# First loads, ternary weights, fetches beside a feed-forward layer, and a token-major root-mean-square layer in a twelve-layer kernel

## The chip, the cores and the metric

The kernel runs on one core of a Trainium2 chip, with its five engines (TensorE or PE, VectorE or DVE, ScalarE or ACT, GpSimd or POOL, SyncE or SP) and the core's 16 DMA engines. The metric is the device time of one execution in microseconds. Three runs of the kernel before took 2623.57 to 2625.31 us, median 2624.46 us.

## The reference, cut to what matters

Twelve layers are added to one residual stream x of 2 x 1024 tokens with 128 features, each on x normalised per token. What the change touches:

```python
x = x + 0.5 * _L0_ffn_ref(_layernorm(x), L0_ffn_W1, ...)     # ffn0a
x = x + _L0_attn_ref(_layernorm(x), L0_attn_Wq, ...)         # the scan over tokens
x = x + 0.5 * _L0_ffn_ref(...)                               # ffn0b
x = x + 0.5 * _L1_ffn_ref(...)                               # 8 experts, one for each token
...
x = x + 0.5 * _L2_ffn_ref(...)                               # ffn2a, and after the attention ffn2b

def _L0_ffn_ref(x, W1, b1, W2, b2):                          # weights become -1, 0 or 1
    h = gelu(x @ ternary(W1).T + b1)                         # 128 -> 512
    return h @ ternary(W2).T + b2                            # 512 -> 128

def _ternary_linear(x, w):                                   # used twice by _L2_ffn_ref, gelu between
    w_t = sign(w) * (abs(w) > 0.5 * mean(abs(w)))
    return (x / (sqrt(mean(x * x, -1)) + 1e-8)) @ w_t.T
```

In `_L2_ffn_ref` the second linear divides each token's 512 gelu values by their root mean square, so one sum of 512 squares is wanted for each token.

## The kernel before, in words

The residual X stays in SBUF as 16 tiles of 128 tokens x 128 features. The program is a row of stages. Each is a block in which every engine has its own list of instructions; engines meet through semaphores inside a block, and at its end all engines, SP too, meet in a barrier (line 54). A stage therefore begins when the slowest engine of the one ahead is done, and SP counts: a block whose SP waits for a transfer ends no earlier than that wait. SP issues nearly all DMAs, in its program's order, on one queue.

At the start come four such stages: `constants` (line 121, POOL), `load_first` (2374: X and 12 small tensors, beside which POOL and DVE build the table `dist`), `blank_rows` (677: POOL clears a tile of 23 x 129 floats a partition, and SP writes it twice to DRAM and waits for both) and `ternary_weights` (230: two weights of 256 KB are loaded, DVE sums their absolute values, PE adds over partitions, DVE makes masks, PE turns them, DVE copies them). Then ln0a, the first of many calls of `normalise`, and ffn0a.

The scan's nine tensors are loaded in a stage of their own behind ln0b (`load`, 2402). The experts' weights are issued by SP in a block of their own behind the scan (`fetch_experts`, 708); `turn_experts` waits for them later. The third pair of layers has its `ternary_weights` ahead of ln2a.

`ffn` (285) works on chunks of 512 tokens with features on partitions. x is split into a high and a low part (ACT, DVE); PE makes p_up (4 blocks of 128 hidden features, two products each); ACT makes gelu into `whole` and copies its high part, DVE makes the low part; PE multiplies both by `down`, and the result is turned back to tokens. With `rms=True` POOL squares `whole` (387), DVE folds four blocks (436), PE adds over partitions (349), DVE copies the mean (449), POOL makes two powers (394 to 397), and DVE scales and adds (412, 416).

## Time and profile before

| | us |
|---|---|
| median of three timed runs | 2624.46 |
| the profiled execution, its own time | 2627.56 |
| its span, first to last instruction | 2625.8 |
| ln0a begins at | 54.90 |
| ffn2a, first to last instruction of the stage | 1189.14 to 1245.51 |
| ffn2b, the same | 2148.28 to 2204.65 |

PE is busy 79% of the span, DVE 64%, ACT 48%, POOL 19%. The page's slices show PE at 1 and 6 tenths in the first two and the DMA engines at 4 tenths in the first; in the 19th slice, where ffn2a lies, PE shows 5 tenths, in the 33rd and 34th, around ffn2b, 7 and 4. A stage is read from the timeline: its first and last instruction, and what stands in brackets behind an instruction that waited (PEq and POOLq are the barrier, seen from an engine's sequencer).

### The profile page before, as it was taken

Reading aid. Unit: us, or ns where it says so; the run is one execution under the profiler, and the core shown is the slowest. Engines: PE = TensorE matmul, PEld = TensorE weight load, DVE = VectorE, ACT = ScalarE, POOL = GpSimd, SP = SyncE. Lnnn points to the kernel's source line nnn. Section 1 sums busy time; section 2 is a strip of 40 time slices with the busy share of each in tenths; the row PEclk is TensorE's granted clock in tenths of the full one; section 3 lists DMA queues with packets and bytes.
Section 4 is the critical chain, followed back from the end, with each engine's and each line's share of the span. In section 5 each row is a group of like instructions: output and inputs, shape, how many; then the busy total and the mean of one; then the engine's idle time right before and its main releaser. Section 6 shows DMA issues by size and latency. Waiting matters only on the chain. (4 is left out here: it accounts for less than half of the span.)

```text
span 2625.8 us, 38157 instructions
## 1 busy us (share of the span) xinstructions
PE 2072.2 (79%) x13491; PEld 1318.6 (50%) x13491; DVE 1683.8 (64%) x3206; ACT 1264.9 (48%) x2383; POOL 506.2 (19%) x510
## 2 busy tenths in 40 slices
PE   1694556278889997555899999999999974996798
PEld 0353434033333332344566666666666642886688
DVE  2575524687778883247677767777777767546645
ACT  0401411136777775113566666666666641443343
POOL 1000134102111111334321222212122214001000
PEclk9897767679999997676899999999999986998799
DMA  4001111211000100110000000000000020000000
GB/s 78 9 0 41 64 45 51 86 34 32 26 26 26 33 19 2 46 42 15 3 7 5 6 6 5 7 5 7 5 6 6 3 85 29 1 1 1 1 1 17
DMA packets 70022, 57.72 MB, mean 22 GB/s; under 512 B 19504, under 2 KB 61424, under 8 KB 69584
## 3 DMA queue, kind: packets, MB, share of 16 engines
...
q8 instruction: 110, 1.80, 0.3%
q14 instruction: 74, 0.60, 0.1%
...
## 5 line engine op out<-in xcount | busy, mean ns | idle before, releaser
L1816 DVE CUSTOM_DVE_ANT_0 mix_h_weights<-mix_h_p_s,mix_h_bias 128x1024 f32<-128x1024 f32 x256 | 312.9, 1222 | 231.5 <-PE mix_h_p_s L1653 181.0
L1347 ACT ACTIVATE mix_a_e<-mix_a_p_e 128x512 f32<-128x512 f32 (+3 forms) x768 | 329.5, 499 | 183.3 <-PE mix_a_p_e L1298 179.5
L1765 ACT ACTIVATE mix_h_weights<-mix_h_weights,mix_h_neg_max 128x1024 f32<-128x1024 f32 x256 | 294.7, 1151 | 89.0 <-DVE mix_h_neg_max L1816 88.6
L1653 PE MATMUL mix_h_p_s<-mix_h_k,mix_h_q 128*128 128x512 f32 x1024 | 332.8, 447 | 3.2 <-POOL mix_h_k L1603 3.2
L1375 DVE TENSOR_REDUCE mix_a_part_max<-mix_a_p_s 128x2 f32<-128x1024 f32 (+1 forms) x256 | 286.4, 1154 | 58.2 <-PE mix_a_p_s L1280 35.4
L1664 PE MATMUL mix_h_p_t<-ident,mix_h_weights 128*128 128x128 f32 x2048 | 265.4, 273 | 0.0
L1653 PEld LDWEIGHTS mix_h_p_s<-mix_h_k,mix_h_q 128*128 128x128 f32 x1024 | 180.9, 190 | 152.5 <-issue 128.8
L1664 PEld LDWEIGHTS mix_h_p_t<-ident,mix_h_weights 128*128 128x128 f32 x2048 | 239.1, 141 | 35.3 <-issue 0.8
L1681 PE MATMUL mix_h_p_y<-mix_h_turned,mix_h_V 128*64 128x512 f32 x1024 | 247.8, 605 | 0.0
L1757 ACT COPY mix_h_turned<-mix_h_p_t 128x512 f32<-128x512 f32 x256 | 149.7, 585 | 170.9 <-PE mix_h_p_t L1664 169.4
L1298 PE MATMUL mix_a_p_e<-mix_a_q,mix_a_k 50*128 50x512 bf16 (+3 forms) x768 | 204.9, 341 | 29.3 <-DMA mix_a_q<-mix_a_max_rows 14.1
L1274 PE MATMUL mix_a_p_s<-mix_a_k,mix_a_q 48*128 48x512 bf16 (+3 forms) x768 | 160.0, 350 | 56.6 <-DMA mix_a_k<-mix_k 41.0
L1595 POOL TENSOR_SCALAR mix_h_bias<-dist 128x1920 f32<-128x1920 f32 x32 | 161.4, 5045 | 112.5 <-DVE mix_h_neg_max L1816 107.5
L1312 PE MATMUL mix_a_p_y<-mix_a_e,mix_V 128*9 128x512 f32 (+3 forms) x1536 | 169.0, 513 | 14.9 <-POOL mix_a_e L1234 13.5
L1825 DVE COPY mix_h_turned<-mix_h_p_t 128x512 f32<-128x512 f32 x256 | 175.8, 687 | 2.0 <-PE mix_h_p_t L1664 2.0
L1298 PEld LDWEIGHTS mix_a_p_e<-mix_a_q,mix_a_k 50*128 50x128 bf16 x768 | 59.9, 95 | 217.6 <-ACT mix_a_e L1347 177.8
L1234 POOL TENSOR_SCALAR_AFFINE_SELECT mix_a_e<-mix_a_e 128x512 f32<-128x512 f32 x128 | 80.8, 634 | 449.4 <-ACT mix_a_e L1347 449.4
L1603 POOL CAST mix_h_k<-mix_h_k 64x512 fp32r<-64x512 f32 x64 | 38.9, 609 | 527.2 <-ACT mix_h_k L1743 527.0
L1681 PEld LDWEIGHTS mix_h_p_y<-mix_h_turned,mix_h_V 128*64 128x64 f32 x1024 | 62.4, 136 | 94.7 <-issue 94.6
L1280 PE MATMUL mix_a_p_s<-mix_masks,mix_halves 64*128 64x128 bf16 x1024 | 90.3, 230 | 0.0
L1274 PEld LDWEIGHTS mix_a_p_s<-mix_a_k,mix_a_q 48*128 48x128 bf16 x768 | 49.1, 97 | 81.9 <-issue 45.2
L1280 PEld LDWEIGHTS mix_a_p_s<-mix_masks,mix_halves 64*128 64x128 bf16 x1024 | 69.5, 102 | 17.9 <-issue 5.0
...
## 6 DMA issues: line engine op xcount, KB each, us to landing
...
```

Of the source, the lines that this page charges most:

```text
L1274: mm = pe.matmul(slot[:, i, at:at + w], q[rows, n, j, g * P:(g + 1) * P], k_[rows, n, j, c * CH:c * CH + w], start=True, stop=False, skip_ ...
L1298: pe.matmul(p_e[at % 3][:, 0:w], k_[rows, n, j // 2, kt * P:(kt + 1) * P], q[rows, n, j // 2, q0:q0 + w], start=True, stop=True).then_inc( ...
L1312: mm = pe.matmul(p_y[32 * j:32 * j + VW, q0 - qc * CH:q0 - qc * CH + w], V[m // QUADS][:, unit + j, kt, :], e[:, (m * NG + n) % 3, j, 0:w] ...
L1347: act.activation(e[:, (m * NG + n) % 3, j % 2 * 2 + j // 2, 0:w], p_e[at % 3][:, 0:w], ACT.Exp).then_inc(e_done, 1)
L1375: ins = dve.tensor_reduce(part_max[:, :, pair, at], slot[:, :, 0:w], AX, ALU.max, negate=True)
L1595: pool.tensor_scalar(bias[u % 2][:, :], dist[:, :], float(np.float32(2.0 ** (-8.0 / (AH - u % AH)))), None, ALU.mult).then_inc(bias_ready, 1)
L1653: mm = pe.matmul(slot[:, keys], q1[u % 2][:, queries], k[u % 2][:, keys], start=(part == 0), stop=stop, skip_group_check=True)
L1664: mm = pe.transpose(p_t[j // TPC][:, j % TPC * P:(j % TPC + 1) * P], weights[g % 3][:, j * P:(j + 1) * P], C.ident[:, :])
L1681: mm = pe.matmul(p_y[half * AD:(half + 1) * AD, :], V[u // HC % 2][:, u % HC, j, :], turned[c][:, j, :], start=(pair == 0), stop=(pair == ...
L1765: act.activation(weights[g % 3][:, :], weights[g % 3][:, :], ACT.Exp, bias=neg_max[:, g % 4:g % 4 + 1], scale=-1.0, accum_out=sums[u % 2][ ...
L1816: dve.tensor_tensor_reduce(weights[g % 3][:, :], p_s[t % 2][:, :], bias[u % 2][:, at:at + SEQ], 1.0, 3.0e38, ALU.add, ALU.min, neg_max[:, ...
L1825: dve.tensor_copy(turned[t // TPC][:, TPC:TPB, at:at + P], p_t[1][:, :].rearrange("p (t a) -> p t a", a=P)).then_inc(t_second, 1)
```

## The change

Five edits. `begin` replaces the four stages at the start by one: SP issues the four ternary weights of both layers (512 KB for each layer), X, the small tensors and then the two writes of blank rows, and waits for the loads but not for the writes; POOL, DVE, PE and ACT make the constants, `dist`, the routing tables and the ternary weights of both layers. `turn_experts` waits for the blank rows. The scan's nine tensors and the experts' weights are issued by SP inside ffn0a's block; the scan's DVE list begins with a wait for its tensors. The `ternary_weights` ahead of ln2a is gone. `ffn_rms` replaces `ffn(rms=True)`: tokens on partitions, tile by tile; gelu of 128 tokens x 512, the sum of squares by ACT's accumulator, PE turns four 128 x 128 blocks, DVE copies them, PE multiplies by `down` in one float32 product instead of a high and a low one, and DVE scales and adds to X in one instruction for each tile.

SP's list around the start, before (moe_a_rows and moe_b_rows are the blank rows in DRAM, ffn_w_raw the first layer's two weights, rows the small tensors):

```order
L2386 DMA rows<-in_L_attn_lmlg_dram 128x128
L2386 DMA rows<-in_L_attn_theta_dram 128x128
L2386 DMA rows<-n_L_attn_last_conv_init_dram 128x128
L2381 UNCONDITIONAL_BRANCH
L701 UNCONDITIONAL_BRANCH
L705 DMA moe_a_rows<-moe_blank_blank 128x23x129
L705 DMA moe_b_rows<-moe_blank_blank 128x23x129
L680 UNCONDITIONAL_BRANCH
L249 UNCONDITIONAL_BRANCH
L251 DMA ffn_w_raw<-in_L_ffn_W_dram 128x4x128
L253 DMA ffn_w_raw<-in_L_ffn_W_dram 128x512
```

The same place now (ffn_Wq to ffn_Wf are the scan's first tensors, issued inside ffn0a):

```order
L248 DMA rows<-in_L_attn_theta_dram 128x128
L248 DMA rows<-n_L_attn_last_conv_init_dram 128x128
L251 DMA moe_a_rows<-ffn_blank 128x23x129
L251 DMA moe_b_rows<-ffn_blank 128x23x129
L232 UNCONDITIONAL_BRANCH
L351 UNCONDITIONAL_BRANCH
L579 DMA ffn_Wq<-in_L_attn_Wq_dram 128x128
L579 DMA ffn_Wk<-in_L_attn_Wk_dram 128x128
L579 DMA ffn_Wv<-in_L_attn_Wv_dram 128x128
L579 DMA ffn_Wf<-in_L_attn_Wf_dram 128x128
```

The weights have moved ahead of the small tensors (four DMAs of begin_raw at the head of the list), the branch that ends the first block now stands right behind the blank rows, and the scan's tensors follow in the next block that has an SP list.

PE's list in ffn2a, before, at the end of the first chunk of 512 tokens:

```order
L323 MATMUL ffn2a_p_up<-ffn2a_xT_high,ffn2_up 128x512
L323 MATMUL ffn2a_p_up<-ffn2a_xT_low,ffn2_up 128x512
L342 MATMUL ffn2a_p_down<-ffn2a_hidden0_high,ffn2_down 128x512
L342 MATMUL ffn2a_p_down<-ffn2a_hidden0_low,ffn2_down 128x512
...
L349 MATMUL ffn2a_p_sq<-ones,ffn2a_folded 128x1 x4
L323 MATMUL ffn2a_p_up<-ffn2a_xT_high,ffn2_up 128x512
L323 MATMUL ffn2a_p_up<-ffn2a_xT_low,ffn2_up 128x512
```

And now, for two tiles of 128 tokens:

```order
L470 MATMUL ffn2a_p_up0<-ffn2_up,ffn2a_xT_high 128x512
L470 MATMUL ffn2a_p_up0<-ffn2_up,ffn2a_xT_low 128x512
L477 MATMUL ffn2a_p_turn1<-ident,ffn2a_whole1 128x128 x4
L485 MATMUL ffn2a_p_out0<-ffn2_down,ffn2a_turned0 128x128 x4
L470 MATMUL ffn2a_p_up1<-ffn2_up,ffn2a_xT_high 128x512
L470 MATMUL ffn2a_p_up1<-ffn2_up,ffn2a_xT_low 128x512
L477 MATMUL ffn2a_p_turn0<-ident,ffn2a_whole2 128x128 x4
L485 MATMUL ffn2a_p_out0<-ffn2_down,ffn2a_turned1 128x128 x4
```

One turn of the new loop holds the up product of a tile, the turning of the tile before it, and the down product of the tile before that; the sums over partitions (p_sq) are gone from PE.

```diff
+def begin(nc, C, I, E, blank, weights, pairs, X):
...
+                def fetch_weights(k):
+                    W1, W2, floor, up, down = weights[k]
+                    sp.dma_start(raw[:, 2 * k, :].rearrange("p (m d) -> p m d", m=MFF),
+                                 W1.rearrange("(m p) d -> p m d", p=P)).then_inc(w_loaded, 16)
+                    sp.dma_start(raw[:, 2 * k + 1, :], W2).then_inc(w_loaded, 16)
+
+                for k in range(len(weights)):
+                    fetch_weights(k)
+                for b in range(BATCH):
+                    sp.dma_start(X[:, b * TPB:(b + 1) * TPB, :], I["L0_attn_x"][b].rearrange("(t p) d -> p t d", p=P)
+                                 ).then_inc(loaded, 16)
+                for dst, src in pairs:
+                    sp.dma_start(dst, src, allow_slow_non_contiguous=True).then_inc(loaded, 16)
+                sp.wait_ge(numbered, 1)
+                for n in "ab":
+                    sp.dma_start(E.rows[n].rearrange("(j p) w -> p j w", p=P), blank[:, :, :]).then_inc(E.blanked, 16)
+                sp.wait_ge(loaded, 16 * (BATCH + len(pairs)))
...
+                chain.step(pool.memset(C.ones[:, :], 1.0))
+                pool.iota(steps[:, :], pattern=[[-1, DIST0 + SEQ]], base=DIST0, channel_multiplier=1).then_inc(stepped, 1)
...
+                pool.memset(blank[:, :, :], 0.0).then_inc(cleared, 1)
+                pool.wait_ge(cleared, 1)
+                pool.iota(blank[:, :, D].bitcast(mybir.dt.int32), pattern=[[P, NSL]], base=TOK, channel_multiplier=1
+                          ).then_inc(numbered, 1)
...
+                dve.wait_ge(stepped, 1)
+                dve.tensor_copy(C.dist[:, :], steps[:, :]).then_inc(signed, 1)
+                dve.wait_ge(signed, 1)
+                dve.tensor_scalar(back[:, :], C.dist[:, :], -1.0, None, ALU.mult).then_inc(signed, 1)
+                dve.wait_ge(signed, 2)
+                dve.tensor_tensor(C.dist[:, :], C.dist[:, :], back[:, :], ALU.max)
+                dve.wait_ge(w_loaded, 16 * NW)
...
+                    dve.tensor_scalar(below[:, w, :], raw[:, w, :], neg_cut[:, w:w + 1], None, ALU.is_lt).then_inc(below_ok, 1)
+                for w in range(NW):
+                    dve.wait_ge(below_ok, w + 1)
+                    dve.scalar_tensor_tensor(out=sign[:, w, :], in0=raw[:, w, :], scalar=cut[:, w:w + 1], in1=below[:, w, :],
+                                             op0=ALU.is_gt, op1=ALU.subtract).then_inc(signed_ok, 1)
+                for k, (W1, W2, floor, up, down) in enumerate(weights):
+                    dve.wait_ge(turned_ok, 2 * k + 2)
+                    dve.tensor_copy(down[:, :, :], turned[:, 2 * k + 1, :].rearrange("p (m d) -> p m d", m=MFF))
...
+def ffn_rms(nc, C, name, X, xnT, up, down, fetch=None):
...
+                def up_product(n):
+                    wait(pe, x_low, n // TPC + 1)
+                    wait(pe, gelu_done, n - 1)
+                    for x in range(2):
+                        mm = pe.matmul(p_up[n % 2][:, :], xT[x][:, n * P:(n + 1) * P], up[:, :], start=(x == 0), stop=(x == 1))
+                    mm.then_inc(up_ready, 1)
+
+                def turn(n):
+                    wait(pe, gelu_done, n + 1)
+                    wait(pe, copied, n - 1)
+                    for m in range(MFF):
+                        mm = pe.transpose(p_turn[n % 2][:, m * P:(m + 1) * P], whole[n % 3][:, m * P:(m + 1) * P], C.ident[:, :])
+                    mm.then_inc(turn_ready, 1)
+
+                def down_product(n):
+                    g, k = n // TPC, n % TPC
+                    wait(pe, copied, n + 1)
+                    wait(pe, added, g - 1)
+                    for m in range(MFF):
+                        mm = pe.matmul(p_out[g % 2][:, k * P:(k + 1) * P], turned[n % 2][:, m * P:(m + 1) * P],
+                                       down[:, m, :].bitcast(F32), start=(m == 0), stop=(m == MFF - 1))
+                    mm.then_inc(down_done, 1)
+
+                for n in range(NT + 2):
+                    if n < NT:
+                        up_product(n)
+                    if 0 <= n - 1 < NT:
+                        turn(n - 1)
+                    if 0 <= n - 2 < NT:
+                        down_product(n - 2)
...
+                def gelu(n):
+                    wait(act, up_ready, n + 1)
+                    wait(act, turn_ready, n - 2)
+                    wait(act, squared, n - 2)
+                    act.activation(whole[n % 3][:, :], p_up[n % 2][:, :], ACT.Gelu).then_inc(gelu_done, 1)
+
+                def sum_squares(n):
+                    wait(act, gelu_done, n + 1)
+                    act.activation(square[n % 2][:, :], whole[n % 3][:, :], ACT.Square, accum_out=sums[:, n:n + 1]).then_inc(squared, 1)
+
+                split(0)
+                split(1)
+                for n in range(NT + 1):
+                    if n < NT:
+                        gelu(n)
+                    if n:
+                        sum_squares(n - 1)
+                    if n % TPC == 1 and n // TPC + 2 < NCH:
+                        split(n // TPC + 2)
...
+                    wait(pool, squared, (g + 1) * TPC)
+                    chain.step(pool.tensor_scalar(root[:, at], sums[:, at], 1.0 / DFF, None, ALU.mult))
+                    chain.step(pool.tensor_tensor(root[:, at], root[:, at], C.half[:, 0:TPC], ALU.pow))
+                    chain.step(pool.tensor_scalar(root[:, at], root[:, at], RMS_EPS, 2.0, ALU.add, ALU.mult))
+                    pool.tensor_tensor(scale[:, at], root[:, at], C.neg_one[:, 0:TPC], ALU.pow).then_inc(scale_ready, 1)
...
+                def copy_turned(n):
+                    wait(dve, turn_ready, n + 1)
+                    wait(dve, down_done, n - 1)
+                    dve.tensor_copy(turned[n % 2][:, :], p_turn[n % 2][:, :]).then_inc(copied, 1)
+
+                def add(g):
+                    wait(dve, scale_ready, g + 1)
+                    wait(dve, down_done, (g + 1) * TPC)
+                    for k in range(TPC):
+                        n = g * TPC + k
+                        ins = dve.scalar_tensor_tensor(out=X[:, n, :], in0=p_out[g % 2][:, k * P:(k + 1) * P],
+                                                       scalar=scale[:, n:n + 1], in1=X[:, n, :], op0=ALU.mult, op1=ALU.add)
+                    ins.then_inc(added, 1)
+
+                split(0)
+                split(1)
+                for n in range(1, NT + 1):
+                    copy_turned(n - 1)
+                    if n % TPC == 1 and n // TPC + 2 < NCH:
+                        split(n // TPC + 2)
+                    if n % TPC == 2 and n > TPC:
+                        add(n // TPC - 1)
+                add(G - 1)
...
+def fetch_scan(sp, I, G):
+    for n in G.W:
+        sp.dma_start(G.W[n][:, :], I[f"L0_attn_{n}"]).then_inc(G.loaded, 16)
+    sp.dma_start(G.bf[:, :], I["L0_attn_bf"].unsqueeze(1)).then_inc(G.loaded, 16)
+    sp.dma_start(G.gamma[:, :], I["L0_attn_gamma"].partition_broadcast(P)).then_inc(G.loaded, 16)
+    sp.dma_start(G.beta[:, :], I["L0_attn_beta"].partition_broadcast(P)).then_inc(G.loaded, 16)
...
-            load(nc, "mix0_load", [(W[n][:, :], I[f"L0_attn_{n}"]) for n in W] + [
-                (Wg[:, :], I["L0_attn_Wg"]), (Wout[:, :], I["L0_attn_Wout"]), (bf[:, :], I["L0_attn_bf"].unsqueeze(1)),
-                (gamma[:, :], I["L0_attn_gamma"].partition_broadcast(P)),
-                (beta[:, :], I["L0_attn_beta"].partition_broadcast(P))])
...
+                    dve.wait_ge(G.loaded, 16 * 9)
...
+            def _(sp):
+                sp.wait_ge(E.blanked, 32)
...
-            blank_rows(nc, E)
             with Stage(nc, "ffn0") as S:
                 up, down = S.sb("up", [P, DFF], F32R), S.sb("down", [P, MFF, D], F32R)
-                ternary_weights(nc, C, "ffn0_w", I["L0_ffn_W1"], I["L0_ffn_W2"], 1e-8, up, down)
+                blank = S.sb("blank", [P, NSL, ROW])
+                raw1, raw2 = S.sb("raw1", [P, NEXP, MFF, D]), S.sb("raw2", [P, NEXP, DFF])
+                G = ScanWeights(S)
+                begin(nc, C, I, E, blank, [(I["L0_ffn_W1"], I["L0_ffn_W2"], 1e-8, up, down),
+                                           (I["L2_ffn_w_up"], I["L2_ffn_w_down"], 0.0, up2, down2)], pairs, X)
                 layer_norm("ln0a")
-                ffn(nc, C, "ffn0a", X, xnT, up, down, b1, b2[:, 0:1])
+
+                def fetch_ahead(sp):
+                    fetch_scan(sp, I, G)
+                    fetch_experts(sp, I, E, raw1, raw2)
+
+                ffn(nc, C, "ffn0a", X, xnT, up, down, b1, b2[:, 0:1], fetch=fetch_ahead)
...
-                gated_scan_mixer(nc, C, I, X, xn, xnT)
-                raw1, raw2 = S.sb("raw1", [P, NEXP, MFF, D]), S.sb("raw2", [P, NEXP, DFF])
-                fetch_experts(nc, I, E, raw1, raw2)
...
-            ternary_weights(nc, C, "ffn2_w", I["L2_ffn_w_up"], I["L2_ffn_w_down"], 0.0, up, down)
...
-            ffn(nc, C, "ffn2a", X, xnT, up, down, rms=True, fetch=lambda sp: fetch_first_heads(sp, I, G))
+            ffn_rms(nc, C, "ffn2a", X, xnT, up2, down2, fetch=lambda sp: fetch_first_heads(sp, I, G))
```

## Rows read from the trace of the kernel before

**Rows 1.** The page's first line: span and instructions.

```profile
span 2625.8 us, 38157 instructions
```

**Rows 2.** Timeline, start to ln0a: start us, us, engine line op out<-in xcount [idle before <-releaser].

```profile
3.00 1.07 SPq L2386 DMA_DIRECT2D X<-in_L_attn_x_dram  x2
...
7.27 2.16 DVE L2400 TENSOR_TENSOR dist<-dist,load_back 128x1920 f32<-128x1920 f32 x1
...
10.50 0.43 SPq L2386 DMA_DIRECT2D rows<-attn_last_conv_init_dram  x1
...
17.08 2.57 POOL L684 MEMSET moe_blank_blank<- 128x2967 f32 x1 [12.24 <-POOLq L54]
...
20.36 4.62 SPq L705 DMA_DIRECT2D moe_b_rows<-moe_blank_blank  x1
...
41.52 0.37 SPq L251 DMA_DIRECT2D ffn_w_raw<-in_L_ffn_W_dram  x1
...
44.93 1.28 DVE L260 TENSOR_REDUCE ffn_w_rows<-ffn_w_raw 128x1 f32<-128x512 f32 x2 [35.51 <-DMA ffn_w_raw<-in_L_ffn_W_dram]
...
50.81 1.97 PE L281 MATMUL ffn_w_turned<-ident,ffn_w_sign 128*128 128x128 f32 x8 [3.95 <-DVE ffn_w_sign L269]
...
54.90 1.65 DVE L165 BATCH_NORM_STATS2 ln0a_stats<-X 128x6 f32<-128x128 f32 x8 [0.73 <-PEq L54]
```

**Rows 3.** Waits of the DMA queue's own engine: engine line <- releaser: us, times, longest.

```profile
SPq L680 <- DMA moe_b_rows<-moe_blank_blank: 15.7, 1, 15.7
```

**Rows 4.** Timeline, the scan's weights.

```profile
105.25 0.34 SPq L2412 DMA_DIRECT2D scan_Wq<-in_L_attn_Wq_dram  x1
...
113.09 0.23 DVE L482 COPY scan_krep_w<-scan_Wk 128x128 f32<-128x128 f32 x1 [10.30 <-PEq L54]
```

**Rows 5.** Timeline of SP and DVE, the experts' weights.

```profile
253.41 0.38 SPq L718 DMA_DIRECT2D ffn_raw<-in_L_ffn_W_dram  x1
...
264.58 6.05 SPq L725 DMA_DIRECT2D moe_br<-in_L_ffn_br_dram  x1
...
271.07 1.86 DVE L165 BATCH_NORM_STATS2 ln0c_stats<-X 128x6 f32<-128x128 f32 x8 [18.37 <-PEq L712]
```

**Rows 6.** Timeline, between the second expert layer and ln2a.

```profile
1157.14 2.36 DVE L979 SCALAR_TENSOR_TENSOR X<-moe_b_y,X 128x1024 f32<-128x1024 f32 x2 [8.82 <-DMA moe_b_y<-moe_results]
...
1174.31 1.65 DVE L165 BATCH_NORM_STATS2 ln2a_stats<-X 128x6 f32<-128x128 f32 x8 [0.73 <-PEq L54]
```

**Rows 7.** Timeline, stage ffn2a.

```profile
1189.14 1.14 ACT L360 CAST ffn2a_xT_high<-xnT 128x512 fp32r<-128x512 f32 x2 [1.11 <-PEq L54]
...
1190.54 0.79 PE L323 MATMUL ffn2a_p_up<-ffn2a_xT_high,ffn_up 128*128 128x512 f32 x1 [3.13 <-DVE ffn2a_xT_low L422]
...
1196.14 0.40 PE L323 MATMUL ffn2a_p_up<-ffn2a_xT_low,ffn_up 128*128 128x512 f32 x1
...
1196.37 0.40 PE L323 MATMUL ffn2a_p_up<-ffn2a_xT_high,ffn_up 128*128 128x512 f32 x1
...
1199.30 2.38 ACT L371 ACTIVATE ffn2a_whole<-ffn2a_p_up 128x512 f32<-128x512 f32 x4 [1.76 <-DVE ffn2a_hidden_low L429]
...
1243.66 1.13 DVE L412 TENSOR_SCALAR ffn2a_hidden_out<-ffn2a_p_turn,ffn2a_scale 128x128 f32<-128x128 f32 x4 [2.54 <-POOL ffn2a_scale L397]
...
1244.82 0.69 DVE L416 TENSOR_TENSOR X<-X,ffn2a_hidden_out 128x512 f32<-128x512 f32 x1
```

**Rows 8.** Timeline, PE weight loads in the soft expert layer.

```profile
2266.67 1.03 PEld L2083 LDWEIGHTS ffn3a_in_p_t<-ident,ffn3a_in_e 128*128 128x128 f32 x8
...
2267.67 1.86 PEld L2100 LDWEIGHTS ffn3a_in_p_w<-xn,ffn3a_in_turned 128*128 128x128 f32 x16
```

**Rows 9.** Windows: us, busy (xcount) by engine, PEclk, DMA share, GB/s.

```profile
317.00:322.00 5.00, 3.73 (x32) 3.25 (x31) 3.35 (x5) 2.82 (x5) 0.00 (x0) 1.00 0.01 3
...
2250.00:2260.00 10.00, 10.00 (x75) 9.20 (x74) 6.62 (x12) 4.64 (x8) 0.00 (x0) 1.00 0.00 0
```

**Rows 10.** DMA queues of the page: packets, MB, share of 16 engines.

```profile
q8 instruction: 110, 1.80, 0.3%
```

More of the change, by code:

```diff
@@ L274, in _ @@
+                for k, (W1, W2, floor, up, down) in enumerate(weights):
+                    dve.wait_ge(turned_ok, 2 * k + 2)
+                    dve.tensor_copy(down[:, :, :], turned[:, 2 * k + 1, :].rearrange("p (m d) -> p m d", m=MFF))
+            @block.scalar
+            def _(act):
+                for k, (W1, W2, floor, up, down) in enumerate(weights):
+                    act.wait_ge(turned_ok, 2 * k + 1)
+                    act.copy(up[:, :], turned[:, 2 * k, :])
             @block.tensor
@@ L275, in _ @@
             def _(pe):
-                pe.wait_ge(summed, 2)
-                pe.matmul(total[:, 0:2], C.ones[:, :], rows[:, :], start=True, stop=True).then_inc(totalled, 1)
-                pe.wait_ge(own, 7)
-                for w in range(2):
+                pe.wait_ge(made, 3)
+                pe.wait_ge(summed, NW)
+                pe.matmul(total[:, 0:NW], C.ones[:, :], rows[:, :], start=True, stop=True).then_inc(totalled, 1)
+                for w in range(NW):
+                    pe.wait_ge(signed_ok, w + 1)
@@ L328, in turn @@
                     wait(pe, out_copied, c + 1)
-                    wait(pe, scaled if rms else added, c)
+                    wait(pe, added, c)
                     for t in range(TPC):
```

307 lines of the change are left out of this document (111 added, 196 removed).

## The prediction, made blind

> **What bounds the kernel now.** I read the first line of the page, then the timeline of the stretches that the change touches, with what ended each wait, then the windows for PE's clock and the queues. No single engine bounds the kernel: it is a row of stages with barriers between, and a stage that loses its idle time gives that time back. The span is 2625.8 us [rows 1]; the profiled execution itself took 2627.56, which is 3.1 above the median 2624.46. The sum is made against 2627.56, and the 3.1 is taken off at the end. A difference under 0.2% (5 us) could not be told from none.
>
> Up to ln0a, at 54.90 us, hardly anything is computed [rows 2]. SP issues loads until 10.93, POOL clears the blank rows only from 17.08, SP writes them and waits 15.7 us for the writes [rows 3], and only at 41.52 issues the first weights. From the first DVE sum over them (44.93) to ln0a takes 9.97 us. Ahead of the scan the first DVE instruction has waited 10.30, behind loads that SP issued only from 105.25 [rows 4]. Behind the scan SP issues the experts' weights from 253.41, its last listed issue alone holds it for 6.05, and ln0c has waited 18.37 [rows 5]. Ahead of ln2a the second expert layer's last addition ends at 1159.50, and ln2a begins at 1174.31 [rows 6]. In ffn2a DVE and POOL pass sums between chunks, and PE waits.
>
> **The start.** After the change DVE's list at the start is: dist, sums of four weights, masks, copies. The iota ahead of dist was in the second block; it now stands behind a few POOL clears in the first, so I take dist's end (9.43 before, from 7.27 + 2.16 [rows 2]) as about 8.2 (7.2 to 9.4). Before, the first sum began 3.4 us after the first weight was issued (44.93 - 41.52); issued first, at about 0.8, four weights are there by about 6, so dist is later than they are. Then the chain of 9.97 changes by: two more sums, half of 1.28 each, +1.28; eight mask instructions for six, PE's idle of 3.95 over nine steps being 0.44 each, +0.9; only the last weight's four turns, of 1.97 / 8 each, stand behind the masks, -1.0; one DVE copy of 0.69 less, since ACT copies the other half, -0.7 [rows 2, 7]. That makes 10.4 and ln0a at 18.6. The other path is SP: its list began with the two X loads at 3.00 and ended at 10.93. Now it begins about 2.2 earlier with four more issues of 0.43 and gaps of 0.05: end 10.6. The blank writes follow. The second of them held SP for 4.62 [rows 2], and behind full queues it may hold it twice that: SP is free at 15.7 to 20.4, and with 0.75 for a barrier ln0a comes at 16.5 to 21.2. I take 20.0, near the later end, as both paths must be done: **34.9 saved**, bounds 31 (both late, and POOL's clear of 2.57 [rows 2] slowing DVE beside it) and 36.3. The writes of blank rows are not cheaper: they last from 19.92 to about 40.8, and now drain beside ln0a and ffn0a. Nobody waits for them before the experts are turned, more than 150 us later, so the wait that `turn_experts` gets is free.
>
> **The scan's weights.** With nine tensors loaded during ffn0a, the scan's copies begin where SP's first issue stood: 113.09 - 105.25 = **7.8 saved** (7.5 to 8.0) [rows 4].
>
> **The experts' weights.** 271.07 - 253.41 = 17.7 go, and ln0c's statistics, which took 1.86 beside the arriving weights instead of 1.65 elsewhere, gain 0.2 [rows 5, 6]: **17.9** (17.4 to 18.2). What hides both loads is ffn0a, about 27 us long. SP must get through them before its barrier: it is held by the blank writes until some 16 us after ln0a's start and then needs 270.63 - 253.41 = 17.2 (264.58 + 6.05 is its end [rows 5]) and nine issues of 0.4 more. ffn0a would run from about 31.5 to 58.5, SP would end at 53.5 to 55. The margin is 3 to 5 us; if that cover is gone, the barrier waits, and it costs up to 8.
>
> **The third pair's weights.** They are made in the new first block. From 1159.50 a barrier of 0.75 remains [rows 6]: 1174.31 - 1160.25 = **14.1** (13.8 to 14.2).
>
> **Token-major layers.** ffn2a now takes 1189.14 to 1245.51 = 56.4 (last addition 1244.82 + 0.69 [rows 7]), and ffn2b the same. A turn of the new loop has for PE two products of 512 columns, 0.23 apart (1196.14 to 1196.37), four turns of 1.03 / 8 = 0.13 at most, and four float32 products, which in the soft layer are two records each: 1.86 for 16 records is 0.93 for 8 [rows 7, 8]. Turns there, one by one, are near 0.12: 0.46 + 0.46 + 0.93 = **1.85 a tile**. ACT has one gelu, 2.38 / 4 = 0.60, a square with its sum that no row shows, at least another 0.60 and at most twice that, and a quarter of a copy of 0.57 (1.14 / 2) [rows 7]: 1.34 to 1.94. DVE has a copy of 0.69 and an addition of 1.13 / 4: 1.0, and a share of the low parts. So PE is the bound, or even with ACT at worst; I take PE. The stage begins with its first product 1.40 after its start, as now (1190.54 - 1189.14). That product took 0.79 and those from 1196.14 took 0.40: the clock is at its lower level for 5.6 us, as now, and about three turns fit into what is left, to 7.2 after the start. Twelve more turns of 1.85 bring the last up product's end to 29.9. Then the last gelu and square (1.2 to 1.8), POOL's chain, the 2.54 that DVE waited for it [rows 7], and four additions of 1.13, with semaphores: end at 36.4. That saves **20.0 for each of the two, 40.0** in all. Low, 16 each: 0.25 us of semaphore time in each of 16 turns. High, 21 to 22: ACT's short price, or a stage that begins at the higher clock. The added waits (turn on gelu, copy on turn, product on copy) each reach back one whole turn and have about 0.9 us to spare.
>
> **Traffic.** ln0a and ffn0a share the queues with blank rows and weights. Statistics beside such traffic were 1.86 for 1.65 [rows 5, 6]; I take 1 lost, between 0 and 5.
>
> **Sum.** 34.9 + 7.8 + 17.9 + 14.1 + 40.0 - 1 = 113.7. 2627.56 - 113.7 - 3.1 is about **2511**. All terms low: 31 + 7.5 + 17.4 + 13.8 + 32 - 5 = 96.7, or 2528; all high: 36.3 + 8.0 + 18.2 + 14.2 + 42 + 0 = 118.7, or 2506.
>
> **Rivals.** *A cold PE.* If PE in the new loop stays at 1.2 GHz, a turn takes 3.7. Turns 3 to 14 then cost 22.2 more, and the products behind the last up product (8.8 instead of 5.1, of which POOL's tail hid a little) another 3: some 25 for each stage, 2561. For it: ffn2a starts at the low clock [rows 7], and gaps in PE's work come in every turn if ACT is slow. Against it: 10 us of the same mixture, long products, turns and float32 products, ran at a granted clock of 1.00, and so did 5 us of little but turns [rows 9]. I give it 7%. The Trainium skill, "TensorE: Matmul & The Clock Gate", Part 4: PE-mode transpose, says that the higher clock does not engage for transposes. By that rule the 0.46 of turns in each tile would be 0.92, some 7 us more for each stage, 2525 in place of 2511; the stretch at 317 us, where turns ran alone at 1.00, does not agree [rows 9].
>
> *SP late.* The same edits, but the barrier at the end of the first block or of ffn0a waits for SP, whose list holds issues that block (4.62 and 6.05 [rows 2, 5]). The fetch then is not hidden but moved. 5 to 8 us back: about 2518. For it: a margin of 3 to 5 us only. Against it: SP's waits in the experts' list were for issues alone, not landings. 9%.
>
> *Slower: instruction code behind data.* The engines' code comes by its own queue, 110 packets [rows 10], beside which the DMA engines now hold 3 MB of blank rows and all weights. If every code fetch of the first 55 us had to wait for a whole drain of the blank rows, 20.8 us, six of them in a row would eat the whole gain, and seven would give 2627.56 + 7 x 20.8 - 113.7 - 3.1, about 2656. For it: new code is needed in every stage, and the statistics of ln0c were 13% slow beside traffic. Against it: the same traffic beside ln0c showed no such stall, only 0.2 us. 2%. The Trainium skill, "DMA: Bandwidth & Descriptors", Queues, rings and completion order, has each DMA engine take turns between the queues by the packet; by that rule a code packet would wait for some packets and not for the drain, and this rival has no price. No run here shows it yet.
>
> **How the numbers follow.** The forecast has 82%, the others 9, 7 and 2. The forecast's own range is 2506 to 2528. SP late adds 5 above it, so 2533, and a stage that begins at the higher clock, half of 5.6 us in each, takes 6 off below, so 2500; a little more for what the sum leaves out makes it 2498 to 2533. The cold PE and the stall lie outside. All but the stall are faster by over 0.2%; no case lands within it, and I leave 1% for one: faster 97%, same 1%, slower 2%.
>
> **What would show it.** ln0a's first statistics at 18.6 to 21.2; the scan's copies within 1 us of the barrier ahead of them; ln0c within 1 us of the scan's end; ln2a within 1 us of the second expert layer's end; ffn2a and ffn2b 36.4 us each, the granted clock at 1.00 from about 7 us after their start, PE without long gaps; SP done in ffn0a ahead of DVE. A granted clock at half in either layer, ACT as the engine that PE waits for, or ffn0a's end set by SP would show the forecast wrong, each in its own term.

## The result and the profile after

The changed kernel took 2508.47 us (median of four runs, 2506.69 to 2511.58), the kernel before 2624.02 (median of four): a ratio of 0.9571, 95% interval 0.9552 to 0.9591. The forecast was 2511 in a range of 2498 to 2533. The profiled execution of the changed kernel has a span of 2509.8 us, 116.0 less than [rows 1].

The kernel is a row of stages, so it is compared stage by stage. The table gives the time from one first statistics instruction to the next in the two traces; stages with unchanged code are in it too, as they show how far a stage moves by itself.

| from, to | before | after | difference |
|---|---|---|---|
| start, ln0a | 54.9 | 22.4 | -32.5 |
| ln0a, ln0b (ffn0a) | 39.1 | 38.6 | -0.5 |
| ln0b, ln0c (scan, experts' fetch) | 177.1 | 151.7 | -25.4 |
| ln0c, ln1a | 51.1 | 51.8 | +0.7 |
| ln1a, ln1b | 118.4 | 117.1 | -1.3 |
| ln1b, ln2a (attention, experts, third weights) | 733.7 | 720.9 | -12.8 |
| ln2a, ln2b (ffn2a) | 72.0 | 51.1 | -20.9 |
| ln2b, ln2c | 887.2 | 887.5 | +0.3 |
| ln2c, ln3a (ffn2b) | 86.4 | 65.2 | -21.2 |
| ln3a to the end | 405.9 | 403.5 | -2.4 |

The start first, as the timeline of the changed kernel shows it (start, duration, engine, line, operation; in brackets idle time and what ended it):

```profile
3.63 3.83 DVE L288 CAST dist<-begin_steps 128x1920 f32<-128x1920 int32 x1 [3.63 <-POOL begin_steps L261]
...
3.88 2.57 POOL L267 MEMSET ffn_blank<- 128x2967 f32 x1
...
10.77 2.46 DVE L295 TENSOR_REDUCE begin_rows<-begin_raw 128x1 f32<-128x512 f32 x4
...
13.47 6.61 SPq L251 DMA_DIRECT2D moe_b_rows<-ffn_blank  x1
...
17.15 3.68 PE L327 MATMUL begin_turned<-ident,begin_sign 128*128 128x128 f32 x16 [3.22 <-DVE begin_sign L307]
...
20.87 0.69 DVE L311 CAST ffn_down<-begin_turned 128x512 fp32r<-128x512 f32 x1 [1.01 <-PE begin_turned L327]
...
22.37 1.65 DVE L145 BATCH_NORM_STATS2 ln0a_stats<-X 128x6 f32<-128x128 f32 x8 [0.82 <-PEq L54]
```

ln0a begins at 22.37 where [rows 2] had 54.90. DVE's chain sets it: its last copy ends at 21.56; SP is done with issuing the last blank write at 20.08. Two rows are unlike what the forecast worked with: the cast at 3.63, which takes 3.83 us while POOL clears the blank rows, and PE's turns, which need 3.68 us and end after the masks.

The fetches, in the timelines of SP and DVE:

```profile
51.33 1.78 SPq L804 DMA_DIRECT2D moe_br<-in_L_ffn_br_dram  x1
...
59.55 0.69 DVE L413 SCALAR_TENSOR_TENSOR X<-ffn0a_p_turn,X 128x512 f32<-128x512 f32 x1 [0.81 <-PE ffn0a_p_turn L370]
...
72.35 0.23 DVE L601 COPY scan_krep_w<-ffn_Wk 128x128 f32<-128x128 f32 x1 [2.56 <-PEq L54]
...
212.69 1.45 DVE L145 BATCH_NORM_STATS2 ln0c_stats<-X 128x6 f32<-128x128 f32 x7 [0.75 <-PEq L54]
...
1098.83 2.36 DVE L1062 SCALAR_TENSOR_TENSOR X<-moe_b_y,X 128x1024 f32<-128x1024 f32 x2 [8.71 <-DMA moe_b_y<-moe_results]
...
1102.50 1.65 DVE L145 BATCH_NORM_STATS2 ln2a_stats<-X 128x6 f32<-128x128 f32 x8 [1.31 <-PEq L54]
```

SP has issued everything at 53.11 and ffn0a ends at 60.24: 7.1 us to spare. DVE waits 2.56 ahead of the scan's copies and 0.75 ahead of ln0c, where [rows 4, 5] had 10.30 and 18.37. Ahead of ln2a the idle time is 1.31 instead of the whole weights stage of [rows 6].

ffn2a, from its first copy to its last addition, with one turn of the loop:

```profile
1116.98 1.14 ACT L501 CAST ffn2a_xT_high<-xnT 128x512 fp32r<-128x512 f32 x2 [0.75 <-PEq L54]
...
1118.38 0.79 PE L470 MATMUL ffn2a_p_up<-ffn_up,ffn2a_xT_high 128*128 128x512 f32 x1 [2.77 <-DVE ffn2a_xT_low L539]
...
1126.15 0.47 PE L470 MATMUL ffn2a_p_up<-ffn_up,ffn2a_xT_high 128*128 128x512 f32 x1
1126.24 0.19 PEld L470 LDWEIGHTS ffn2a_p_up<-ffn_up,ffn2a_xT_low 128*128 128x128 f32 x1
1126.47 0.40 PE L470 MATMUL ffn2a_p_up<-ffn_up,ffn2a_xT_low 128*128 128x512 f32 x1
1126.47 0.59 PEld L477 LDWEIGHTS ffn2a_p_turn<-ident,ffn2a_whole 128*128 128x128 f32 x4
1126.70 0.60 PE L477 MATMUL ffn2a_p_turn<-ident,ffn2a_whole 128*128 128x128 f32 x4
...
1127.14 1.06 PE L485 MATMUL ffn2a_p_out<-ffn_down,ffn2a_turned 128*128 128x128 f32 x8
...
1127.95 0.47 PE L470 MATMUL ffn2a_p_up<-ffn_up,ffn2a_xT_high 128*128 128x512 f32 x1
...
1151.37 1.13 DVE L551 SCALAR_TENSOR_TENSOR X<-ffn2a_p_out,ffn2a_scale,X 128x128 f32<-128x128 f32 x4 [2.21 <-POOL ffn2a_scale L532]
```

The stage lasts 35.5 us (1116.98 to 1152.50) where [rows 7] give 56.4. A turn is 1.80 us, from 1126.15 to 1127.95, and PE has no gap in it. The windows of both kernels (us, busy time and count of PE, PEld, DVE, ACT, POOL, then the granted clock, DMA share, GB/s) show the other half of it. Before, two windows late in ffn2a:

```profile
1226.00:1232.00 6.00, 3.12 (x14) 2.58 (x15) 4.30 (x10) 0.00 (x0) 5.16 (x3) 0.56 0.02 4
1232.00:1238.00 6.00, 4.43 (x15) 3.31 (x14) 4.88 (x4) 0.00 (x0) 1.47 (x2) 0.50 0.00 0
```

And after, the start of ffn2a and its middle:

```profile
1119.00:1124.00 5.00, 5.00 (x20) 4.05 (x19) 2.08 (x3) 3.94 (x9) 0.00 (x0) 0.50 0.50 156
...
1130.00:1136.00 6.00, 6.00 (x47) 5.45 (x47) 3.67 (x8) 4.14 (x11) 1.47 (x3) 1.00 0.01 3
```

PE's longest wait in ffn2a before (engine, tile, line, releaser: us in total, times, longest):

```profile
PE ffn2a_p_sq L349 <- DVE ffn2a_folded L436: 10.3, 4, 3.5
```

Before, PE was busy for 34.2 of the 56.4 us, waited 10.3 of the rest for DVE's folded sums, and had a granted clock of 0.68 over the stage. After, the clock is at half until some 7 us after the stage's start (5.8 us after its first product, at 1118.38) and at 1.00 from then to the end.

### The profile page after: what moved, and what is told of

It reads as the page before. It is cut to its first block and busy times, and to the rows that moved or that the text cites. A ratio compares the mean times of both kernels' runs of the same rounds, so it can differ in the third digit from the quotient of the medians.

```text
span 2509.8 us, 38518 instructions
## 1 busy us (share of the span) xinstructions
PE 2065.1 (82%) x13713; PEld 1323.5 (53%) x13713; DVE 1632.4 (65%) x3166; ACT 1269.7 (51%) x2417; POOL 477.7 (19%) x510
## 5 line engine op out<-in xcount | busy, mean ns | idle before, releaser
L1458 DVE TENSOR_REDUCE mix_a_part_max<-mix_a_p_s 128x2 f32<-128x1024 f32 (+1 forms) x256 | 286.3, 1154 | 60.4 <-PE mix_a_p_s L1363 39.1
L1747 PEld LDWEIGHTS mix_h_p_t<-ident,mix_h_weights 128*128 128x128 f32 x2048 | 239.0, 141 | 35.5 <-issue 0.8
L1357 PE MATMUL mix_a_p_s<-mix_a_k,mix_a_q 48*128 48x512 bf16 (+3 forms) x768 | 162.1, 353 | 55.4 <-DMA mix_a_k<-mix_k 40.0
L1395 PE MATMUL mix_a_p_y<-mix_a_e,mix_V 128*9 128x512 f32 (+3 forms) x1536 | 169.9, 516 | 14.9 <-POOL mix_a_e L1317 13.5
L1686 POOL CAST mix_h_k<-mix_h_k 64x512 fp32r<-64x512 f32 x64 | 39.1, 610 | 527.3 <-ACT mix_h_k L1826 527.1
```

The source lines that it names most:

```text
L1357: mm = pe.matmul(slot[:, i, at:at + w], q[rows, n, j, g * P:(g + 1) * P], k_[rows, n, j, c * CH:c * CH + w], start=True, stop=False, skip_ ...
L1395: mm = pe.matmul(p_y[32 * j:32 * j + VW, q0 - qc * CH:q0 - qc * CH + w], V[m // QUADS][:, unit + j, kt, :], e[:, (m * NG + n) % 3, j, 0:w] ...
L1458: ins = dve.tensor_reduce(part_max[:, :, pair, at], slot[:, :, 0:w], AX, ALU.max, negate=True)
L1747: mm = pe.transpose(p_t[j // TPC][:, j % TPC * P:(j % TPC + 1) * P], weights[g % 3][:, j * P:(j + 1) * P], C.ident[:, :])
```

## The experiments

Each kernel below is the changed kernel with one edit, except the last two. A single run's total is a poor witness here: the stretch from ln1b to ln2a, whose code no run but one touches, took 713.7 to 727.4 us in them. The granted clock moves with it: 0.86 with PE busy for 533.7 us in rms_back, 0.84 and 546.9 in blank_waited. The runs were also spread over three chips, on which the kernel before took 2619.02, 2614.79 and 2627.4 us (the last a median of nine runs), so a total below can't be set against 2508.47 to a few us. So each verdict rests on the stage that the edit touches. Stage times in us:

| run | start to ln0a | ln0a to ln0b | ln0b to ln0c | ln1b to ln2a | ln2a to ln2b | ln2c to ln3a |
|---|---|---|---|---|---|---|
| changed kernel | 22.4 | 38.6 | 151.7 | 720.9 | 51.1 | 65.2 |
| pool_late | 20.4 | 39.1 | 151.6 | 719.8 | 51.3 | 65.4 |
| blank_waited | 35.1 | 39.1 | 152.1 | 727.4 | 51.1 | 65.4 |
| best_start | 19.1 | 40.3 | 152.3 | 717.3 | 50.8 | 65.5 |
| fetch_back | 22.4 | 38.8 | 172.1 | 727.0 | 50.9 | 63.9 |
| fetch_ln0b | 22.4 | 38.6 | 160.6 | 716.9 | 51.1 | 65.3 |
| weights_back | 20.0 | 38.6 | 152.7 | 735.5 | 50.2 | 65.1 |
| rms_back | 22.4 | 39.5 | 152.6 | 713.7 | 70.8 | 84.5 |
| square_thrice | 22.4 | 39.6 | 152.1 | 720.6 | 61.0 | 75.0 |
| half_down | 22.2 | 39.1 | 152.2 | 713.7 | 45.9 | 59.2 |
| warm_pe | 22.4 | 38.6 | 151.7 | 724.8 | 48.8 | 63.6 |
| best | 18.6 | 39.1 | 151.7 | 717.6 | 48.5 | 63.9 |
| best_half | 19.9 | 39.8 | 151.8 | 721.2 | 43.4 | 58.3 |

**What made the first cast slow.**

```diff
+                pool.wait_ge(signed, 3)
                 pool.memset(blank[:, :, :], 0.0).then_inc(cleared, 1)
...
+                dve.tensor_tensor(C.dist[:, :], C.dist[:, :], back[:, :], ALU.max).then_inc(signed, 1)
```

> POOL clears the tile of blank rows only after DVE has finished dist. Theory: the first DVE cast took 3.83 us instead of 1.16 because POOL's memset ran beside it; then it takes 1.2 here, dist ends near 8.2 instead of 10.85, and DVE's chain ends some 2.6 us earlier, about 19. SP's second blank write then sets the barrier (it ended at 20.08), so ln0a begins at 20.8 to 21 instead of 22.37, and the whole takes about 2507. Rival: the first loads slow the cast; then it still takes about 3.8 and ln0a begins at 22.4, 2508.5.

Timeline of this run:

```profile
3.63 1.32 DVE L289 CAST dist<-begin_steps 128x1920 f32<-128x1920 int32 x1 [3.63 <-POOL begin_steps L261]
...
8.25 2.46 DVE L296 TENSOR_REDUCE begin_rows<-begin_raw 128x1 f32<-128x512 f32 x4
...
13.23 6.15 SPq L251 DMA_DIRECT2D moe_b_rows<-ffn_blank  x1
...
20.38 1.65 DVE L145 BATCH_NORM_STATS2 ln0a_stats<-X 128x6 f32<-128x128 f32 x8 [1.45 <-PEq L54]
```

The cast takes 1.32 us instead of 3.83 with the same loads on the queues. So POOL's memset held it. The sums begin 2.5 us earlier, and SP, which has issued the second blank write at 19.38, sets the barrier: ln0a comes 2.0 earlier (1.4 to 1.6 were expected). The total was 2507.65. The Trainium skill, "Trainium Architecture — The Big Picture", What this means for kernel authors, has VectorE and GpSimd share a pair of ports under an exclusive lock; a cast that ends 1.0 us after the memset beside it ends, and is short without it, agrees. The cast had begun 0.25 us ahead of the memset and was still the one that waited.

**What the wait for the blank rows was worth.**

```diff
                 sp.wait_ge(loaded, 16 * (BATCH + len(pairs)))
+                sp.wait_ge(E.blanked, 32)
```

> SP also waits in the first block until the two blank writes have landed. Theory: the drain, some 20.8 us as before the change, is worth its whole length: the writes are issued at 13.0 and 13.5, land at 34 to 38, ln0a begins at 35 to 39 instead of 22.4, and nothing comes back later: 13 to 17 us more, 2521 to 2526. Rival: the drain beside ln0a and ffn0a slows those two; then they take 2 to 5 us less than their 38.6 here, and the whole is only some 10 us longer, 2518.

```profile
35.14 1.65 DVE L145 BATCH_NORM_STATS2 ln0a_stats<-X 128x6 f32<-128x128 f32 x8 [13.58 <-PEq L54]
```

ln0a comes 12.8 us later, and ln0a to ln0b takes 39.1: nothing is given back. Leaving the writes in flight is worth its full 12.8, a little under the 13 to 17 expected. The total was 2531.81, with a span 20.3 us longer; 6.5 of these lie between ln1b and ln2a, which the edit does not touch.

**Taking dist and the blank rows off the path.** ACT makes dist with one Abs and clears the rows, and the writes and the wait for small tensors move into ln0a's block:

```diff
-                sp.wait_ge(loaded, 16 * (BATCH + len(pairs)))
+                sp.wait_ge(loaded, 16 * BATCH)
...
+                act.activation(C.dist[:, :], steps[:, :], ACT.Abs)
...
+                act.copy(blank[:, :, 0:D], C.zeros[:, 0:D].unsqueeze(1).to_broadcast([P, NSL, D])).then_inc(cleared, 1)
```

> The table dist is made by ACT in one instruction and the blank rows are cleared by ACT, SP writes the blank rows in ln0a's block, and the first block waits for X and the weights alone, the small tensors being waited for in ln0a's block. Theory: DVE's sums begin when the weights have landed, 6 to 7 us, and the chain from the sums to the last copy takes 10.7 as in the run with POOL late (8.25 to 18.93): ln0a begins at 17.5 to 18.5 instead of 22.37, 4 to 5 us gained and none lost in ln0a and ffn0a. Rival: the weights land later than 8 us behind each other's packets, so that dist was not on the path; then ln0a begins at 19.5 or later. Second rival: the blank writes in ln0a push SP's list in ffn0a past its end, and ln0b comes later by up to 3.

```profile
7.44 2.46 DVE L288 TENSOR_REDUCE begin_rows<-begin_raw 128x1 f32<-128x512 f32 x4 [7.44 <-DMA begin_raw<-in_L_ffn_w_down_dram]
...
19.06 1.06 DVE L150 BATCH_NORM_STATS2 ln0a_stats<-X 128x6 f32<-128x128 f32 x5 [0.82 <-PEq L54]
...
49.93 1.99 SPq L801 DMA_DIRECT2D moe_br<-in_L_ffn_br_dram  x1
```

The weights land at 7.44, half a microsecond later than expected, and ln0a begins at 19.06: 3.3 earlier, under the 4 to 5 expected, and 1.7 of it is lost again by ln0b. SP was done in ffn0a at 51.92, well before the stage's end, so it is not the second rival. The windows show a candidate: the last 8.7 us of ffn0a here had a granted clock of 0.70, where the changed kernel's last 8 had 1.00. Other runs fit it. `best`, with the same start, had 1.00 in its last 8 us of ffn0a and took 39.1 from ln0a to ln0b; rms_back and square_thrice, with the start of the changed kernel, had 0.71 and 0.79 and took 39.5 and 39.6. So the loss goes with the clock rather than with the blank rows in ln0a's block; no edit was made to show it as the cause.

**Both fetches back at their old places.**

```diff
+                load_block(nc, lambda sp: (fetch_scan(sp, I, G), sp.wait_ge(G.loaded, 16 * 9)))
                 gated_scan_mixer(nc, C, G, X, xn, xnT)
+                load_block(nc, lambda sp: fetch_experts(sp, I, E, raw1, raw2))
```

> The scan's nine tensors are loaded in a block of their own behind ln0b again, the experts' weights issued in one behind the scan, all else as changed. Theory: both fetches were hidden whole in ffn0a and cost nothing there: ln0b to ln0c 177 us again instead of 151.7, ln0a to ln0b unchanged at 38.6 to 39.1, 25 us longer in all. Rival: the traffic in ffn0a slowed it; then ln0a to ln0b is 1 to 3 us shorter here, below 38, and the whole only 22 to 24 longer.

The waits of DVE between ln0b and ln0c (engine, line, releaser: us in total, times, longest):

```profile
DVE ln0c_stats L145 <- PEq L2376: 13.7, 1, 13.7
...
DVE scan_krep_w L601 <- PEq L2376: 10.0, 1, 10.0
```

ln0b to ln0c grows by 20.4, not by 25. The scan's wait is back (10.0 for 2.56: 7.4), the experts' is back only in part (13.7 for 0.75: 13.0). SP's list for the experts took 12.6 here and 17.2 before; the last issue held it 2.00 us, where [rows 5] show 6.05. What made that one long is open. The stretch with ffn0a, now without the traffic, takes 38.8 for 38.6: no cost of the traffic shows, and the rival falls. The total was 2534.3.

**The fetch in a stage that is too short for it.** The fetches are issued in ln0b's block:

```diff
-                ffn(nc, C, "ffn0a", X, xnT, up, down, b1, b2[:, 0:1], fetch=fetch_ahead)
-                layer_norm("ln0b")
+                ffn(nc, C, "ffn0a", X, xnT, up, down, b1, b2[:, 0:1])
+                layer_norm("ln0b", fetch=fetch_ahead)
```

> The scan's and the experts' weights are fetched inside ln0b instead of ffn0a. ln0b lasts 10.5 us, SP's list for them took 19.5 (33.57 to 53.1). Theory (the forecast's rival of SP late, made to happen): the barrier at ln0b's end waits for SP, the scan's copies come 6 to 9 us later relative to ln0b's start (11.3 before), the whole is 2515 to 2518. Rival: with the queues empty SP gets through its list in time, and nothing is lost, 2508 to 2510.

```profile
78.04 2.00 SPq L809 DMA_DIRECT2D moe_br<-in_L_ffn_br_dram  x1
...
80.94 0.23 DVE L606 COPY scan_krep_w<-ffn_Wk 128x128 f32<-128x128 f32 x1 [11.17 <-PEq L54]
```

SP issues from 60.97 to 80.04, and the scan's copies follow 0.9 later. They come 8.6 us later than in the changed kernel, inside the 6 to 9 expected. So SP late is a real mechanism, and what kept it away is the margin in ffn0a. The total, 2514.97, was 6.5 longer.

**The third pair's weights back ahead of ln2a.** The first block then makes one layer's weights only.

```diff
+            ternary_weights(nc, C, "ffn2_w", I["L2_ffn_w_up"], I["L2_ffn_w_down"], 0.0, up2, down2)
             layer_norm("ln2a", again="rms")
```

> The third pair's ternary weights are prepared in a stage of their own ahead of ln2a again, and the first block makes one layer's weights only. Theory: the stage comes back, X's last addition to ln2a 14.8 us instead of 1.3 (13.5 longer), and the first block gets shorter by what the second layer cost there: DVE's chain by two sums, four masks and a turn, some 4 us, of which SP's end at about 19 lets 2 to 2.5 through, ln0a at 19.9 to 20.4. In all 11 to 11.5 longer. Rival: the second layer's weights cost the start nothing because SP's list sets its end; then ln0a stays at 22.3.

```profile
48.48 7.00 SPq L804 DMA_DIRECT2D moe_br<-in_L_ffn_br_dram  x1
...
1096.03 2.36 DVE L1062 SCALAR_TENSOR_TENSOR X<-moe_b_y,X 128x1024 f32<-128x1024 f32 x2 [8.87 <-DMA moe_b_y<-moe_results]
...
1114.66 1.64 DVE L145 BATCH_NORM_STATS2 ln2a_stats<-X 128x6 f32<-128x128 f32 x8 [0.73 <-PEq L54]
```

From the last addition's end (1098.39) to ln2a it is now 16.3 us instead of 1.3, so 15.0 longer (13.5 expected); ln0a begins at 20.0, 2.4 earlier, as expected. Making the second pair of weights early gains 15.0 in one place and costs 2.4 in the other. The total was 2522.75. One row bears on SP late: the last of the experts' issues held SP for 7.00 us here, so that it was done at 55.48, only 2.4 us ahead of ffn0a's last addition (57.88).

**The old layers in the new kernel.** ffn2a and ffn2b call the function of before, with `rms=True`.

> ffn2a and ffn2b are made in chunks of 512 tokens again, all else as changed. Theory: the token-major layers bring what the forecast took, and in their own stages only: ln2a to ln2b 71 to 72 us again instead of 51.1, ln2c to ln3a 86 instead of 65.2, the whole 41 to 42 us longer, 2545 to 2551. Rival: part of the 42 came from the changed neighbourhood (weights prepared long before, no stage of weights ahead of ln2a); then these stages stay 3 us or more below 72 and 86.

ln2a to ln2b takes 70.8 and ln2c to ln3a 84.5, 39.0 us more than after; the total was 2544.97. The layers' form brings 39 of the 42 us that these stages lost; some 3 us (72.0 to 70.8, 86.4 to 84.5) came from elsewhere. Of these, 2.2 lie in the layers themselves, which take 55.4 and 55.1 instead of 56.4 at a granted clock of 0.72 and 0.69 instead of 0.68; the cause was not tried apart.

**How far the cold PE was.**

```diff
+                    for j in range(2):
+                        act.activation(more[2 * j + n % 2][:, :], whole[n % 3][:, :], ACT.Square, accum_out=more_sums[:, j * NT + n:j * NT + n + 1])
                     act.activation(square[n % 2][:, :], whole[n % 3][:, :], ACT.Square, accum_out=sums[:, n:n + 1]).then_inc(squared, 1)
```

> ACT squares each tile three times in ffn2a and ffn2b (two results unused), so that ACT and not PE is the bound. ACT's turn is then about 1.22 + 2 x 0.72 = 2.7 us, PE's work 1.80 in it. Theory A: gaps of 0.9 us a turn leave PE's granted clock at 1.00 and a turn takes 2.7: each stage 12 to 13 us longer, 2533. Theory B, the forecast's cold rival: with gaps in every turn the clock falls to half for most of the stage, a turn takes near 3.6, each stage 20 to 25 us longer, 2550 to 2558.

Windows of ffn2a, and ACT's gelu at the start of two turns:

```profile
1130.00:1136.00 6.00, 4.67 (x34) 3.72 (x34) 2.93 (x7) 6.00 (x19) 2.36 (x4) 1.00 0.01 3
1136.00:1142.00 6.00, 5.40 (x40) 4.22 (x38) 2.08 (x3) 6.00 (x20) 2.08 (x4) 1.00 0.00 1
```

```profile
1134.83 0.59 ACT L508 ACTIVATE ffn2a_whole<-ffn2a_p_up 128x512 f32<-128x512 f32 x1
...
1137.14 0.60 ACT L508 ACTIVATE ffn2a_whole<-ffn2a_p_up 128x512 f32<-128x512 f32 x1
```

ACT is the bound (6.00 of 6.00), a turn takes 2.31 us, and the clock stays at 1.00 in spite of gaps. Theory A holds in kind: 9.9 and 9.8 us a stage rather than 12 to 13, because a square with its sum costs ACT 0.61 in a row of them, not 0.72. Gaps of half a microsecond in each turn did not bring the cold PE.

**Is PE the bound?**

```diff
-        turned = [S.sb(f"turned{k}", [P, DFF]) for k in range(2)]
+        turned = [S.sb(f"turned{k}", [P, DFF], F32R) for k in range(2)]
...
-                                       down[:, m, :].bitcast(F32), start=(m == 0), stop=(m == MFF - 1))
+                                       down[:, m, :], start=(m == 0), stop=(m == MFF - 1))
```

> The turned hidden values are rounded to the format of the high parts when DVE copies them, and the down product runs once in that format instead of in float32 (the low part of the hidden values is left out). Theory: PE is the bound of the new loop, 1.80 us a turn of which the down product takes about 0.88; if the product in this format takes half or less, ACT becomes the bound at 1.2 to 1.3 us a turn and each stage is 6 to 8 us shorter, 12 to 16 in all. Rival 1: products of 128 columns take as long in this format as in float32, turn 1.8, no change. Rival 2: ACT or semaphores bound the loop already, no change though PE's down product is shorter.

One turn of PE in this run, from its first up product to that of the next turn:

```profile
1125.74 0.45 PE L470 MATMUL ffn2a_p_up<-ffn_up,ffn2a_xT_high 128*128 128x512 f32 x1
...
1126.62 0.64 PE L485 MATMUL ffn2a_p_out<-ffn_down,ffn2a_turned 128*128 128x128 f32 x4
...
1127.09 0.45 PE L470 MATMUL ffn2a_p_up<-ffn_up,ffn2a_xT_high 128*128 128x512 f32 x1
```

The down product is four records instead of eight, 0.47 instead of 0.81 from its start to the next up product, and the turn falls from 1.80 to 1.35. The stages are 5.2 and 6.0 us shorter, under the 6 to 8 expected. PE was the bound, and it stays the bound here: from 1126 to 1132 it is busy for 6.00 of 6.00 us, ACT for 5.26. The total was 2496.01.

**PE busy ahead of the stage.**

```diff
+                        if warm is not None:
+                            for _ in range(2 if g else 10):
+                                pe.matmul(idle[:, :], warm[:, 0:P], warm[:, :], start=True, stop=True)
                         pe.wait_ge(normed, g + 1)
...
+                for _ in range(6):
+                    pe.matmul(idle[:, :], up[:, 0:P], up[:, :], start=True, stop=True)
```

> PE multiplies weights by themselves into an unused bank during ln2a and ln2c and ahead of the first product of ffn2a and ffn2b (results unused), so that it enters these stages busy. Theory: the 5 to 6 us at half the granted clock at the stage's start cost half of that; now the first products run at 0.23 us apart and each stage is 2.5 to 3 us shorter, 5 to 6 in all. Rival: the low clock there does not come from PE's idle time before; then the stage begins at half as before, and the extra products may add up to 1 us.

```profile
1121.51 0.41 PE L475 MATMUL ffn2a_p_up<-ffn_up,ffn2a_xT_high 128*128 128x512 f32 x1
1121.76 0.39 PE L475 MATMUL ffn2a_p_up<-ffn_up,ffn2a_xT_low 128*128 128x512 f32 x1
1121.99 0.39 PE L475 MATMUL ffn2a_p_up<-ffn_up,ffn2a_xT_high 128*128 128x512 f32 x1
```

The first products run 0.23 to 0.25 apart instead of 0.43, at a granted clock of 1.00 (1118 to 1124) instead of 0.50, and the stages are 2.3 and 1.6 us shorter: PE's idle time before the stage is what its low clock there comes from, and the price is 1.6 to 2.3, under the 2.5 to 3 expected. The total, 2513.84, does not show it: ln1b to ln2a took 3.9 us more and ln1a to ln1b 1.9 more in this run.

**Together.** `best` is best_start with warm_pe; `best_half` adds half_down's edit, and so leaves out the low part of the hidden values too.

> The first block with ACT's dist, blank rows written in ln0a's block, and PE kept busy ahead of both token-major layers, together. Theory: the parts add: ln0a at 19.1, ln2a to ln2b 48.8, ln2c to ln3a 63.6, some 4 to 7 us less than the changed kernel, a ratio to the kernel before of 0.954 to 0.956 beside 0.957. Rival: where the clock rises within ffn0a and the attentions shifts with every change ahead of them and gives back as much; ratio 0.957 or more.

> The same with the down product of the token-major layers run once on rounded hidden values, as in half_down. Theory: its 5 and 6 us a stage add to the others: ratio 0.950 to 0.952, some 2490 to 2497 us. Rival: with PE's turn at 1.35 and a warm start the loop is bound by ACT's 1.24 or the stage's tail, and only half of the warm start's gain is left: 0.952 to 0.953.

`best` has a ratio of 0.9534 to the kernel before, interval 0.9508 to 0.9560, which overlaps that of the changed kernel: its edits add up in their stages (18.6, 48.5, 63.9), but the total does not tell it from the changed kernel. `best_half` has 0.9517, 0.9497 to 0.9537, clear of 0.9552: it is faster than the changed kernel. From `best` its total does not tell it, as the intervals overlap, but its two layers' stages are 5.1 and 5.6 us shorter. ffn2a and ffn2b add up there (43.4 and 58.3), the start does so in part (19.9).

## Why the prediction was right, and where a step was off

The mechanism held: the kernel is a row of stages, and each idle stretch that went was gained whole, with nothing late behind it. That the total came within 3 us is luck in part: the start, the fetches and the weights brought 3.3 us less than forecast (2.4, 0.3 and 0.6), the layers and the traffic 3.6 more (2.1 and 1.5), and stages of unchanged code 2.0, where one such stretch alone moves by 14 from run to run. By the terms of the sum:

- *The start*, 34.9 forecast, 32.5 measured; ln0a at 22.37 lies outside the 18.6 to 21.2 that the prediction named as its sign. Two terms were mis-sized and one choice made up for part of it. dist's end was put at 8.2 and was 10.85: the clear of POOL was priced at nothing for DVE and kept for the lower bound only. The chain from the sums to ln0a was put at 10.4 and took 11.6 (10.77 to 22.37): masks and cuts ran 0.4 longer than taken, and the turns behind them saved 0.4 instead of 1.0, since PE needed 0.92 a weight (3.68 / 4) and DVE finished a weight's sign every 0.68. The 1.4 added for SP, which would have ended the block at 20.8, covered part of both. SP's blocked issue was within its bounds (6.61 in 4.62 to 9.24), but its list reached the blank writes at 13.00 and not at 10.6, mostly as the two loads of X and the two issues behind them took 1.63 and 3.68 instead of 1.07 and 2.06.
- *The fetches*, 7.8 + 17.9 = 25.7 forecast, 25.4 measured. SP was done at 53.1, just ahead of the 53.5 to 55 forecast, but that range does not follow from its own terms: 20.0 + 16 + 17.2 + 9 x 0.4 is 56.8, and leaves a margin of 1.7, not 3 to 5. It was 7.1, because SP began at 33.57 and not at 36, its list took 19.5 instead of 20.8, and ffn0a ended at 60.24 instead of 58.5. That the undone edit gives back only 20.4 says that the 17.9 is a figure of that trace, with its issue of 6.05, and not a fixed price of the fetch.
- *The third pair's weights*, 14.1 forecast, 13.5 measured (14.81 to 1.31 between the last addition and ln2a). The remaining barrier was put at 0.75 and is 1.31.
- *The layers*, 40.0 forecast, 42.1 measured. A turn of 1.80 for 1.85, PE as the bound, 1.40 to the first product, 5 to 6 us at the low clock: as worked out. The stage lasted 35.5 instead of 36.4: its last up product ended 29.5 us after the start for 29.9, with twelve turns shorter by 0.05, and what lies behind that took 6.0 for 6.5.
- *Traffic*, 1 lost in the forecast, 0.5 gained, and none in fetch_back either. The statistics of ln0a took 1.65 as elsewhere; the step from one slow instruction in [rows 5] to a loss in two stages failed.

Of the rivals, SP late was 7.1 us from coming true, 2.4 to 9.4 in the runs with the fetch in ffn0a, and costs 8.6 where it does, in ln0b; the cold PE did not come even with ACT as the bound; the stall on instruction code did not show: the instruction queue moved 112 packets, and up to ln0b DVE's longest wait is 4.1 us, for ACT. The rule that the prediction weighed from the Trainium skill ("TensorE: Matmul & The Clock Gate", Part 4: PE-mode transpose), that the higher clock does not engage for transposes, would have made the layers' four turns 0.9 us a tile; they took 0.44 (1126.70 to 1127.14) at a granted clock of 1.00, so the rows go against it here as they did in [rows 9]. In the kernel before PE ran nothing but turns from 311.10 to 320.7, and the granted clock rose in them, from 0.50 (310 to 315 us) to 1.00 (317 to 322).
